# A two-layer Perceiver block on eight cores: row groups in the scan and the router, distances in halves, and two key weight slices on another queue

## The chip, the cores and the metric

The kernel runs on the 8 cores of one Trainium2 chip. Each core has its own engines: TensorE (PE, matrix products, with weight loads as PEld), VectorE (DVE), ScalarE (ACT), GpSimd (POOL) and SyncE (SP, which here only issues DMAs). The cores don't exchange anything: each takes one of the two batch elements and the numbers of its own 32 rows, computes most stages for all 128 rows of its batch element, and writes its own 32 rows at the end. The metric is the device time of the slowest core in microseconds (us). Cores 0 to 3 are one die, cores 4 to 7 the other.

## What is computed

x is 2 x 128 x 512, the context 2 x 2048 x 384, all float32. Six sublayers follow each other, each of the form x = x + f(layernorm(x)):

```python
x = x + L0_xattn(ln(x), ctx)   # 8 heads of 64, softmax over 2048 context rows
x = x + L0_attn(ln(x))         # gated linear attention, 16 heads: a scan over 128 steps
x = x + L0_ffn(ln(x))          # router: the 64 rows with the highest gate attend to each other, 16 heads of 32
x = x + L1_xattn(ln(x), ctx)   # one head of 512 over the context
x = x + L1_attn(ln(x))         # self-attention, scores dot^2 / (|q|^2 + |k|^2 - 2 dot + eps), 16 heads of 32
x = x + L1_ffn(ln(x))          # 16 experts with sigmoid gates
```

The three stages that the change touches most:

```python
# scan (L0_attn): state = state * g + k v^T ; out = q . state ; then a norm per head and a gate silu(x Wg + bg)
# router (L0_ffn): scores = q k^T / sqrt(32); softmax; times v; times gate
# self-attention (L1_attn): scores = dot*dot / (q_norm_sq + k_norm_sq - 2.0*dot + 1e-6) + causal mask
```

## The kernel before

Every engine has its own program, in an order written out by hand; the engines meet only at semaphores. Many matrix operands are full float32: one product then shows as two LDWEIGHTS and two MATMUL records in the trace; transposes and the split products (a high and a low part in fp32r) show as one record each. PE's stream is the backbone. `stay_warm(n, bank)` puts n products of the identity, whose result nobody reads, in places where PE would otherwise wait.

**Start** (`project_keys(0)`, from L1276 and L1301's helpers): PE waits for the identity, runs `stay_warm(14, 4)` (28 records), then turns (transposes) the first context slice, and alternates products of slice d with turning slice d + 1. The three context slices (128 columns of 512 context rows, in pieces of 512 bytes) are issued by SP one after the other (L421); the three 256 KB slices of the key weights Wk are issued by ACT (L644). DVE rounds each Wk slice to its high part (L906), takes the context's low part and the weights' low part (L887), in that order, slice by slice.

**Scan**: after the projections of q, gates, k and v, DVE forms `q_dec` (L1030) and from it `q_masked`, one copy of q for each of the 8 heads of a group with all other heads set to zero (four operations at L1036), and the decayed keys `k_dec[i]` for four time blocks (L1041). PE runs two gate tiles (products of 512 x 128 with Wg), then for each block two products `k_dec[i]` x `q_masked` over all 128 rows with 256 columns (16 records), the result of block i in a bank of its own. DVE multiplies each with the causal mask (`gprob_t`, L1054). PE then computes gate tile 2, the weighing of the centred values (L1276, `gprob_t`,`gv`, 32 records), the variances (`gsq`,`head_sum`), gate tile 3 between the two variances, and the output product with `gwo`. ACT makes the sigmoids (L698, L704, L705) and inverse deviations (L714, L715), lays the rows of X into two banks (`lay_rows(2, ...)`, L576 `PS<-X`), and DVE finishes with `gated` (L1061) and `scan_output` (L1068, L1070).

**Router**: the chosen rows' queries and keys are projected (`fw_q`, `fw_k`), copied by ACT (`f_qk`), turned by PE, and DVE copies the keys (`f_kt`, L1100) and makes masked queries for two heads a product (`f_qm`, L1101). `chosen_scores` is 4 products of 128 rows by 64 columns for each half (8 records). `shifted` (L1111, L1112) subtracts the maximum, ACT takes the exponential (L759), PE turns it (`turn_chosen_probs`), DVE and ACT copy it (`f_pt`, L1137 and L576), and `weigh_chosen` multiplies by the values in products over 64 rows each. `chosen_values` (products with `fw_v`) is laid between these steps.

**Self-attention**: queries for the core's 32 rows, keys for all 128, both turned; `a_kt` (L1214), squares on ACT (L809, L811), then on PE the query squares, the dot products and the key squares, all 512 columns wide, then the product for the values (`aw_v`). DVE copies the dots (`a_dot`, L1219), adds (`a_inv`, L1223); ACT takes Ln and Exp (L816, L817) for the reciprocal; DVE forms the scores and their maxima (L1227, L1228, L1230), and so on. The epsilon is put into the bank by a product of `dist_eps` while DVE takes the norm; `e_sel_raw` (the experts' selector, needed by the last stage) is turned just ahead of the attention's weighing.

Helpers: L1276 is the line of every product (`mm`), L1301 of every turn, L576 of every copy by ACT, L887 of every low part, L1886 of the experts' grouped products. `link` waits for the instruction just issued on the same engine.

## Time and profile before

| | us |
|---|---|
| median of 4 timed runs (256.89 to 257.73) | 257.2 |
| the profiled execution, its own time | 258.53 |
| its slowest core's span (core 7) | 256.4 |
| the other cores' spans | 254.2 to 256.2 |

So 2.1 us of the profiled execution lie outside the slowest core's span. A row of the timeline reads: start, duration, engine, line, operation, result and operands, how many were merged (x), and in brackets how long the engine had been idle and what ended that. A row of the chain of work reads: start, duration, engine and result. A row of the stretches view gives, for each stretch, the busy time and record count of each engine, then TensorE's granted clock (1.00 is full speed) and the DMA share. A row of a tile's view gives the count and durations.

### The profile page before, as it was taken

The numbers are of one execution on the slowest core, as the hardware profiler recorded it, in microseconds if no ns is written. First come the engines' busy times: TensorE is split into PE (matmuls) and PEld (weight loads), VectorE is DVE, ScalarE is ACT, GpSimd is POOL, SyncE is SP. The second block draws the span as 40 slices with busy tenths as digits, with TensorE's granted clock in tenths as the row PEclk, the third lists the DMA queues.
The fourth block names the chain that finished last, engine by engine and source line by source line (L and its number), as shares of the span: only waits on it lengthen the run. The fifth ranks groups of instructions, "written<-read, shape, count | busy, mean of one in ns | idle before, by whom it ended". The sixth has DMA issues, their size and how long they took to land.

```text
span 256.4 us, 4359 instructions; the slowest of 8 cores (254.2 to 256.4 us)
## 1 busy us (share of the span) xinstructions
PE 245.5 (96%) x1743; PEld 197.1 (77%) x1743; DVE 134.3 (52%) x277; ACT 117.1 (46%) x270; POOL 32.3 (13%) x41
## 2 busy tenths in 40 slices
PE   7999999999999999999999999899999998999996
PEld 7778888888887888888878966766688797684652
DVE  0579264555065686767507693635212552537432
ACT  2186456256352777666724438713322332126210
POOL 1000700000000000000925000194221000100000
PEclk9999999999999999999999999999799999999999
DMA  6995800000001300596899790550069689999100
GB/s 146 275 278 61 229 8 4 1 0 3 0 0 14 149 3 0 194 268 197 270 266 291 230 247 13 139 150 0 3 119 287 214 247 249 271 308 337 67 4 13
DMA packets 24036, 35.58 MB, mean 139 GB/s; under 512 B 4208, under 2 KB 10432, under 8 KB 24016
## 3 DMA queue, kind: packets, MB, share of 16 engines
q1 hardware_dynamic: 23584, 34.52, 47.0%
q10 hardware_dynamic: 432, 0.79, 1.2%
q8 instruction: 14, 0.23, 0.4%
q14 instruction: 6, 0.05, 0.1%
HBM read 35.24 MB, written 0.07 MB: 138 GB/s over the span
## 4 chain that ended last, share of the span: by engine, by line
PE 83%; DVE 7%; ACT 4%; DMA 3%; issue 2%; SPq 0%; DVEq 0%; ACTq 0%
PE PS L1276 69%; PE PS L1301 11%; PE PS L1886 3%; DMA ctx_in<-in_ctx 3%; DVE bn L871 1%; DVE XN L879 1%; DVE negmax L923 0%; ACT rstd L590 0%; DVE mv L873 0%; DVE xn_own L879 0%; ACT rstd L591 0%; ACT probs L627 0%; ACT c_p L782 0%; DVE gate_junk L1080 0%; DVE c_max L1157 0%
## 5 line engine op out<-in xcount | busy, mean ns | idle before, releaser
L887 DVE TENSOR_TENSOR kst<-PS,kst 64x512 fp32r<-64x512 f32 x32 | 22.0, 688 | 23.4 <-ACT kst L576 22.8
L576 ACT ACTIVATE kst<-PS 64x512 fp32r<-64x512 f32 x32 | 19.0, 594 | 13.1 <-PE PS L1276 12.7
L627 ACT ACTIVATE probs<-PS,negmax 128x512 f32<-128x512 f32 x32 | 21.6, 686 | 5.1 <-DVE negmax L926 5.1
L923 DVE TENSOR_REDUCE negmax<-PS 128x1 f32<-128x1024 f32 x16 | 19.2, 1218 | 2.0 <-PE PS L1276 2.0
L1276 PE MATMUL PS<-wkv_hi,ct_hi 128*128 128x512 f32 x48 | 19.1, 397 | 0.0
L1276 PE MATMUL PS<-wkv_lo,ct_hi 128*128 128x512 f32 x48 | 18.7, 390 | 0.0
L1276 PE MATMUL PS<-wkv_hi,ct_lo 128*128 128x512 f32 x48 | 18.7, 390 | 0.0
L1276 PE MATMUL PS<-ident 128*128 128x128 f32 x116 | 16.8, 295 | 1.6 <-POOL ident L509 1.6
L1276 PE MATMUL PS<-ct_hi,wkv_hi 128*128 128x512 f32 x48 | 18.0, 396 | 0.3 <-DVE wkv_lo L887 0.2
L1301 PE MATMUL PS<-ident,probs 128*128 128x128 f32 x128 | 18.1, 273 | 0.0
L1276 PE MATMUL PS<-ct_lo,wkv_hi 128*128 128x512 f32 x48 | 17.9, 394 | 0.0
L1301 PEld LDWEIGHTS PS<-ident,probs 128*128 128x128 f32 x128 | 15.2, 140 | 3.5 <-ACT probs L627 0.7
L554 POOL TENSOR_TENSOR cx_lo<-cx,cx_hi 128x1536 fp32r<-128x1536 f32 x4 | 13.7, 3438 | 33.1 <-DVE f_gate L1093 24.8
L1276 PEld LDWEIGHTS PS<-ident 128*128 128x128 f32 x116 | 15.6, 209 | 2.8 <-POOL ident L509 1.6
L1276 PE MATMUL PS<-ct_hi,wkv_lo 128*128 128x512 f32 x48 | 17.7, 389 | 0.0
L933 DVE COPY probs_t<-PS 128x512 f32<-128x512 f32 x16 | 10.9, 687 | 9.3 <-PE PS L1301 9.3
L1276 PE MATMUL PS<-probs_t,vx 128*64 128x128 f32 x256 | 15.7, 276 | 0.0
L576 ACT ACTIVATE vx<-PS 128x512 f32<-128x512 f32 x14 | 8.4, 601 | 15.7 <-PE PS L1276 15.7
L1276 PEld LDWEIGHTS PS<-probs_t,vx 128*64 128x64 f32 x256 | 13.8, 137 | 1.4 <-issue 1.3
L1276 PE MATMUL PS<-kst,q_hi 128*128 128x512 f32 x32 | 14.3, 447 | 0.4 <-ACT probs L627 0.4
L540 POOL CAST gwv_hi<-gwv 128x512 fp32r<-128x512 f32 x4 | 2.4, 611 | 90.7 <-DMA gwo<-in_L_attn_Wo 90.7
L576 ACT ACTIVATE probs_t<-PS 128x512 f32<-128x512 f32 x16 | 9.5, 602 | 8.1 <-PE PS L1301 8.1
(324 smaller groups left out, 492.5 us busy)
## 6 DMA issues: line engine op xcount, KB each, us to landing
e_val<-in_L_ffn_values SPq DMA_DIRECT2D x4, 1024.0 KB, 11.9
cx<-in_ctx SPq DMA_DIRECT2D x2, 1536.0 KB, 11.2
ctx_in<-in_ctx SPq DMA_DIRECT2D x3, 768.0 KB, 10.1
wq_x<-in_L_xattn_Wq SPq DMA_DIRECT2D x1, 1024.0 KB, 16.0
wo_x<-in_L_xattn_Wo SPq DMA_DIRECT2D x1, 1024.0 KB, 5.2
gwv<-in_L_attn_Wv SPq DMA_DIRECT2D x1, 1024.0 KB, 5.6
gwg<-in_L_attn_Wg SPq DMA_DIRECT2D x1, 1024.0 KB, 13.1
gwo<-in_L_attn_Wo SPq DMA_DIRECT2D x1, 1024.0 KB, 16.0
```

Source lines behind the costliest of these rows:

```text
L540: link(pool.tensor_copy(gwv_hi[:, k, :], gwv[:, k, :]))
L554: pool.tensor_tensor(cx_lo[:, here, :], cx[:, here, :], cx_hi[:, here, :].bitcast(F32), ALU.subtract).then_inc(cxlo_done, 1)
L576: return act.activation(out_ap, in_ap, ACT.Copy, scale=scale)
L627: act.activation(probs[:, j, :], PS[:, j, :], ACT.Exp, bias=negmax[:, n:n + 1], accum_out=sums[:, n, j:j + 1]).then_inc(exp_done, 1)
L871: ins = dve.bn_stats(bn[0:rows, c, :], PS[0:rows, ROW_BANKS[i][c], 0:W])
L879: dve.tensor_scalar(xn[:, half], PS[0:rows, ROW_BANKS[i][c], 0:W], mv[0:rows, 0:1], rstd[0:rows, :], ALU.subtract, ALU.mult).then_inc(xn_r ...
L887: return dve.tensor_tensor(out_ap, full, high.bitcast(F32), ALU.subtract)
L923: ins = dve.tensor_reduce(negmax2[:, n, i:i + 1], PS[:, 2 * i:2 * i + 2, :], AX.XY, ALU.max, negate=True)
L933: dve.tensor_copy(probs_t[n % 3][:, j, :], PS[:, TURN_BANKS[(NCH * n + j) % len(TURN_BANKS)], :]).then_inc(pt_dve, 1)
L1276: return pe.matmul(bank_ap, lhsT, rhs, start=first, stop=last)
L1301: return pe.transpose(out_ap, in_ap, ident[0:n, 0:n])
L1886: ins = pe.matmul(PS[tile(g, OWN), bank, 0:width], lhsT(g, k), rhs(g, k), start=k == 0, stop=k == slices - 1)
```

## The change

1. **Start.** Wk slices 1 and 2 are issued by SP, between the context slices, no longer by ACT, which issues slice 0 alone.
2. **Scan.** The eightfold masked q is gone. ACT makes two copies of `q_dec`, one with the odd and one with the even heads of 16 rows zero (`q_pair`, Identity with a scale per partition, a new sum `odd_even` made early). PE runs each block's product as 4 row groups of 32 rows (two heads each): 32 products of 32 rows by 64 columns in place of 8 of 128 rows by 256 columns; row group r writes bank r. They start after one gate tile instead of two; gate tiles 1, 2 and 3 follow them. DVE waits for all four blocks at once. The laying of X's rows moves from ACT to DVE.
3. **Router.** `f_kt` and `f_qm` are gone; ACT copies the turned queries and keys in one (`f_qkt`), and the scores are 8 products a half, each of 32 rows by 64 columns, at 4 row positions and 2 column positions. The scale 32^-0.5 moves into the exponential. The scores of half 0 stand earlier in PE's order and the values' products are dealt out anew.
4. **Self-attention.** Keys, dots, key squares and distances go in two halves of 256 columns; the query squares are 4 products of one column, whose sum comes in as a bias of Ln (then one Ln for each of the four tiles). The `dist_eps` product is gone, the selector is turned in its place, with 6 in place of 4 `stay_warm` products after it, and `own_rows_into` stands where two `stay_warm(1, ...)` were.

```diff
-SCAN_BANKS = (0, 2, 6, 1)
+ROW_GROUPS = 4
+GV_BANK = 6
 WK_BANKS = (7, 5, 1, 3)
+GATE_BANKS = (5, 5, 7, 6)
 ROW_BANKS = {1: (0, 2), 2: (1, 2), 3: (3, 6), 4: (3, 1), 5: (4, 7)}
...
         e_ps = sem("e_ps")
@@ -419,6 +427,9 @@
             for d in range(KC):
                 src = a["ctx_768"][0, 0:CH, tile_cols(d)].rearrange("(t p) d -> p t d", p=P)
                 sp.dma_start(ctx_in[0][:, :, tile_cols(d)], src).then_inc(ctx_first[d], 16)
+                if d + 1 < KC:
+                    sp.dma_start(wkv_raw[:, 0, d + 1, :], a["L0_xattn_Wk"][(d + 1) * P:(d + 2) * P, :]
+                                 ).then_inc(wk_in[d + 1], 16)
             wide(wkv_raw[:, 1, :, :], a["L0_xattn_Wv"], wv_in)
...
-            for d in range(KC):
-                act.dma_start(wkv_raw[:, 0, d, :], a["L0_xattn_Wk"][d * P:(d + 1) * P, :]).then_inc(wk_in[d], 16)
+            act.dma_start(wkv_raw[:, 0, 0, :], a["L0_xattn_Wk"][0:P, :]).then_inc(wk_in[0], 16)
...
+            act.wait_ge(own_ready, 6)
+            act.wait_ge(dq_done, 2)
+            for e in range(2):
+                act.activation(q_pair[:, e, :], q_dec[:, :], ACT.Identity, scale=odd_even[:, e:e + 1]).then_inc(qmask_done, 1)
...
             gate_exp(0, GU01_PS)
             link(gate_exp(1, GU01_PS))
             gate_sigmoid(0)
-            act.wait_ge(x_done, 2)
-            lay_rows(2, 1, 3)
             gate_exp(2, GU2_PS)
+            link(gate_exp(3, GU3_PS))
             square_weighed(0)
             square_weighed(1)
-            lay_rows(2, 0, 4)
             inverse_deviation(0)
-            link(gate_exp(3, GU3_PS))
             gate_sigmoid(1)
             inverse_deviation(1)
...
             for i, bank in enumerate((4, 0)):
                 act.wait_ge(f_ps, (FQK0_PS, FQK1_PS)[i])
                 copy(f_qk[:, HALVES[i]], PS[:, bank, 0:W]).then_inc(f_act, 1)
+                act.wait_ge(f_ps, (FQKT0_PS, FQKT1_PS)[i])
+                copy(f_qkt[:, PAIRS_OF_TILES[i], :], by_tile((5, 2)[i], 2)).then_inc(f_act, 1)
             for i in range(2):
                 here = slice(4 * i, 4 * i + 4)
                 act.wait_ge(fsub_done, i + 1)
-                act.activation(f_p[:, here, :], f_p[:, here, :], ACT.Exp).then_inc(fexp_done, 1)
+                act.activation(f_p[:, here, :], f_p[:, here, :], ACT.Exp, scale=MDH ** -0.5).then_inc(fexp_done, 1)
...
             for i, pair in enumerate(PAIRS_OF_TILES):
+                act.wait_ge(a_dve, (AK0_DONE, AK1_DONE)[i])
+                act.activation(a_k2[:, pair, :], a_kt[:, pair, :], ACT.Square).then_inc(a_act, 1)
+            act.wait_ge(a_dve, AQ2_DONE)
+            for i, pair in enumerate(PAIRS_OF_TILES):
+                act.wait_ge(a_dve, (ADOT0_DONE, ADOT1_DONE)[i])
+                act.activation(a_d2[:, pair, :], a_dot[:, pair, :], ACT.Square, scale=-0.5)
                 act.wait_ge(aden_done, i + 1)
-                link(act.activation(a_inv[:, pair, :], a_inv[:, pair, :], ACT.Ln))
+                for m in (2 * i, 2 * i + 1):
+                    ins = act.activation(a_inv[:, m, :], a_inv[:, m, :], ACT.Ln, bias=a_q2[:, m:m + 1])
+                link(ins)
                 act.activation(a_inv[:, pair, :], a_inv[:, pair, :], ACT.Exp, scale=-1.0).then_inc(ainv_done, 1)
...
-            link(dve.tensor_tensor(q_dec[:, :], PS[:, 4, 0:GF * P], dq[:, :], ALU.mult))
+            dve.tensor_tensor(q_dec[:, :], PS[:, 4, 0:GF * P], dq[:, :], ALU.mult).then_inc(dq_done, 1)
             dve.wait_ge(g_act, KSC_DONE)
             for i in range(NBLK):
-                if i % 2 == 0:
-                    for f in range(GF):
-                        cols = slice(f * P + BLK * i, f * P + BLK * (i + 2))
-                        dve.tensor_tensor(q_masked[:, :, cols], q_dec[:, cols].unsqueeze(1).to_broadcast([P, HPF, 2 * BLK]),
-                                          head16[:, :].unsqueeze(2).to_broadcast([P, HPF, 2 * BLK]), ALU.mult
-                                          ).then_inc(qmask_done, 1)
...
+            dve.wait_ge(gs_ps, NBLK)
             for i in range(NBLK):
                 n, t = BLK * (i + 1), slice(BLK * i, BLK * (i + 1))
-                dve.wait_ge(gs_ps, i + 1)
-                dve.tensor_tensor(gprob_t[0:n, :, t], PS[0:n, SCAN_BANKS[i], :].rearrange("p (h t) -> p h t", t=BLK),
-                                  upto[0:n, t].unsqueeze(1).to_broadcast([n, GH, BLK]), ALU.mult).then_inc(gpt_done, 1)
+                dve.tensor_tensor(gprob_t[0:n, :, t].rearrange("p (r g) t -> p r g t", r=ROW_GROUPS),
+                                  PS[0:n, 0:ROW_GROUPS, i * P:(i + 1) * P].rearrange("p r (g t) -> p r g t", t=BLK),
+                                  upto[0:n, t].unsqueeze(1).unsqueeze(1).to_broadcast([n, ROW_GROUPS, GH // ROW_GROUPS, BLK]),
+                                  ALU.mult).then_inc(gpt_done, 1)
...
+            gated(0)
+            dve.wait_ge(opened_ps, 4)
+            for c, half in enumerate(HALVES):
+                dve.tensor_copy(PS[:, ROW_BANKS[2][c], 0:W], X[:, half]).then_inc(laid_done, 1)
+            scan_output(0)
+            gated(1)
+            scan_output(1)
...
-            for i, bank in enumerate((5, 2)):
-                both = PAIRS_OF_TILES[i]
-                dve.wait_ge(f_ps, (FQKT0_PS, FQKT1_PS)[i])
-                dve.tensor_copy(f_kt[:, both, :], by_tile(bank, 2)[:, :, CAP:P]).then_inc(f_dve, 1)
-                dve.tensor_tensor(f_qm[:, both, :, :, :].rearrange("p m i h t -> p m (i h) t"),
-                                  by_tile(bank, 2)[:, :, 0:CAP].unsqueeze(2).to_broadcast([P, 2, HPT, CAP]),
-                                  head_scale[:, :].unsqueeze(1).unsqueeze(3).to_broadcast([P, 2, HPT, CAP]),
-                                  ALU.mult).then_inc(f_dve, 1)
...
+            for i, pair in enumerate(PAIRS_OF_TILES):
+                dve.wait_ge(a_ps, (AK0_PS, AK1_PS)[i])
+                dve.tensor_tensor(a_kt[:, pair, :], by_tile((3, 6)[i], 2),
+                                  a_bqk[:, KD + 2 * i:KD + 2 * i + 2].unsqueeze(2).to_broadcast([P, 2, P]), ALU.add
+                                  ).then_inc(a_dve, 1)
+
+            def take_dot(i):
+                dve.wait_ge(a_ps, (ADOT0_PS, ADOT1_PS)[i])
+                dve.tensor_copy(a_dot[:, PAIRS_OF_TILES[i], :], by_tile((7, 0)[i], 2)).then_inc(a_dve, 1)
+
+            def distances(i):
+                pair = PAIRS_OF_TILES[i]
+                dve.wait_ge(a_dve, (ADOT0_DONE, ADOT1_DONE)[i])
+                dve.wait_ge(a_ps, (ADEN0_PS, ADEN1_PS)[i])
+                dve.tensor_tensor(a_inv[:, pair, :], by_tile((2, 4)[i], 2), a_dot[:, pair, :], ALU.add
                                   ).then_inc(aden_done, 1)
+
+            take_dot(0)
+            dve.wait_ge(a_ps, AQ2_PS)
+            dve.tensor_scalar(a_q2[:, :], PS[:, 1, 0:KD], SQ_EPS, None, ALU.add).then_inc(a_dve, 1)
+            distances(0)
+            take_dot(1)
+            distances(1)
...
-            pe.wait_ge(wk_done, 4)
+            pe.wait_ge(g_act, KSC_DONE)
             def gate_tile(m):
                 return full_mm(PS[:, GATE_BANKS[m], tile(m % 2)], lambda k: gwg[:, k, tile(m)], lambda k: XT[:, k, :], KD)
 
             gate_tile(0)
-            gate_tile(1).then_inc(g_ps, 1)
+            pe.wait_ge(wk_done, 4)
             pe.wait_ge(x_done, 2)
-            pe.wait_ge(g_act, KSC_DONE)
+            pe.wait_ge(dq_done, 2)
+            pe.wait_ge(qmask_done, 2)
             for i in range(NBLK):
                 n = BLK * (i + 1)
-                pe.wait_ge(qmask_done, GF * (i // 2 + 1))
                 pe.wait_ge(kdec_done, i + 1)
-                if SCAN_BANKS[i] == 1:
-                    pe.wait_ge(gvc_done, 1)
                 for f in range(GF):
                     c = f * P + BLK * i
-                    ins = mm(PS[0:n, SCAN_BANKS[i], f * HPF * BLK:(f + 1) * HPF * BLK], k_dec[i][:, f, :],
-                             q_masked[:, :, c:c + BLK], True, True)
+                    for r in range(ROW_GROUPS):
+                        rows = tile(r, P // ROW_GROUPS)
+                        ins = mm(PS[0:n, r, i * P + 2 * BLK * f:i * P + 2 * BLK * (f + 1)],
+                                 k_dec[i][rows, f, :], q_pair[rows, :, c:c + BLK], True, True)
                 ins.then_inc(gs_ps, 1)
-            pe.wait_ge(gpt_done, NBLK - 2)
-            open_rows(2, 1)
+            gate_tile(1).then_inc(g_ps, 1)
             gate_tile(2).then_inc(g_ps, 1)
+            pe.wait_ge(gvc_done, 1)
+            gate_tile(3).then_inc(g_ps, 1)
             pe.wait_ge(gpt_done, NBLK)
             open_rows(2, 0)
+            open_rows(2, 1)
...
             variance(0)
-            gate_tile(3).then_inc(g_ps, 1)
             variance(1)
...
-                pe.wait_ge(f_dve, (FQM0_DONE, FQM1_DONE)[half])
+                pe.wait_ge(f_act, (FQKT0_DONE, FQKT1_DONE)[half])
                 for m in (0, 1):
-                    for i in range(2):
-                        ins = mm(PS[:, bank, tile(2 * m + i, CAP)],
-                                 f_qm[:, 2 * half + m, i, :, :].rearrange("p h t -> p (h t)"), f_kt[:, 2 * half + m, :],
-                                 True, True)
+                    for head in range(HPT):
+                        i, h = divmod(head, 2)
+                        rows = tile(head, MDH)
+                        ins = mm(PS[tile(h, CAP), bank + i, tile(m, CAP)], f_qkt[rows, 2 * half + m, 0:CAP],
+                                 f_qkt[rows, 2 * half + m, CAP:2 * CAP], True, True)
                 ins.then_inc(fs_ps, 1)
...
+            pe.wait_ge(f_act, FSELT_DONE)
+            chosen_scores(0, 3)
+            turn_queries_and_keys(1, 2)
             chosen_values((0,))
-            turn_queries_and_keys(1, 2)
-            chosen_scores(0, 7)
-            chosen_values((1,))
-            pe.wait_ge(f_act, FSELT_DONE)
-            chosen_scores(1, 3)
-            chosen_values((2, 3)).then_inc(f_ps, 1)
-            turn_chosen_probs(0, 0)
+            pe.wait_ge(x_done, 4)
+            chosen_scores(1, 0)
+            chosen_values((1, 2))
+            turn_chosen_probs(0, 7)
+            chosen_values((3,)).then_inc(f_ps, 1)
             turn_chosen_probs(1, 2)
...
-            mm(PS[:, 2, :], upto[:, 0:1].to_broadcast([P, P]), dist_eps[:, :].to_broadcast([P, D]), True, False)
-            stay_warm(4, 7)
-            pe.wait_ge(own_ready, 6)
+            pe.wait_ge(esel_in, 16)
+            for k in range(KD):
+                ins = turn(PS[:, 2, tile(k, EXP_N)], e_sel_raw[:, tile(k)])
+            ins.then_inc(e_ps, 1)
+            stay_warm(6, 7)
+            pe.wait_ge(own_ready, 5)
...
+            dot_products(0, 7)
             pe.wait_ge(a_act, AQM2_DONE)
+            pe.wait_ge(x_done, 8)
             for m in range(KD):
-                mm(PS[:, 2, tile(m)], query(a_qm2, m), quarter[:, :], False, False)
-            pe.wait_ge(a_dve, AK_DONE)
-            for m in range(KD):
-                ins = mm(PS[:, 7, tile(m)], query(a_qm, m), a_kt[:, m, :], True, True)
+                ins = mm(PS[:, 1, m:m + 1], query(a_qm2, m), quarter[:, 0:1], True, True)
             ins.then_inc(a_ps, 1)
-            pe.wait_ge(a_act, AK2_DONE)
-            mm(PS[:, 2, :], by_head, flat(a_k2[:, :, :]), False, True).then_inc(a_ps, 1)
+            key_squares(0, 2)
+            dot_products(1, 0)
+            key_squares(1, 4)
...
             turn_own_probs(0, 0)
-            stay_warm(1, 1)
+            pe.wait_ge(bias_added, 3)
+            own_rows_into(0)
             pe.wait_ge(a_dve, AV_DONE)
             pe.wait_ge(a_act, APT0_DONE)
             weigh_own(0)
             turn_own_probs(1, 2)
-            stay_warm(1, 3)
+            own_rows_into(1)
```

## Rows read from the trace of the kernel before

**Rows 1.** The page: engine totals, and the chain of work by engine.
```profile
PE 245.5 (96%) x1743; PEld 197.1 (77%) x1743; DVE 134.3 (52%) x277; ACT 117.1 (46%) x270; POOL 32.3 (13%) x41
...
PE 83%; DVE 7%; ACT 4%; DMA 3%; issue 2%; SPq 0%; DVEq 0%; ACTq 0%
```

**Rows 2.** Spans and mean granted clocks of two cores.
```profile
core 5: 255.1 us, clock 1.000
...
core 7: 256.4 us, clock 0.993
```

**Rows 3.** Start on core 0, timeline of PE: identity products, turning of slice two.
```profile
1.57 6.24 PE L1276 MATMUL PS<-ident 128*128 128x128 f32 x28 [1.57 <-POOL ident L509]
...
9.97 0.60 PE L1301 MATMUL PS<-ident,ctx_in 128*128 128x128 f32 x4
```

**Rows 4.** Start on core 7, the same view.
```profile
9.18 0.66 PE L1301 MATMUL PS<-ident,ctx_in 128*128 128x128 f32 x4 [0.45 <-DMA ctx_in<-in_ctx]
```

**Rows 5.** Scan, timeline of core 7: masked queries, gates, scores, masks, weighing.
```profile
145.83 1.29 DVE L1036 TENSOR_TENSOR q_masked<-q_dec,head 128x512 f32<-128x512 f32 x2
...
146.09 1.95 PE L1276 MATMUL PS<-XT,gwg 128*128 128x128 f32 x16
...
147.97 4.08 PE L1276 MATMUL PS<-q_masked,k_dec 128*32 128x256 f32 x16
...
150.72 2.46 DVE L1054 TENSOR_TENSOR gprob_t<-PS,upto 32x512 f32<-32x512 f32 x4
...
153.55 1.08 PE L1276 MATMUL PS<-gprob_t,gv 128*32 128x128 f32 x32
```

**Rows 6.** Scan's end, the same view: gate tile 3's exponential.
```profile
156.39 0.37 ACT L698 ACTIVATE gsig<-PS,g_nbg 128x128 f32<-128x128 f32 x1
```

**Rows 7.** Router, timeline of core 7: masked queries, turn, scores, maximum, values, weighing.
```profile
169.90 0.68 DVE L1101 TENSOR_TENSOR f_qm<-PS,head_scale 128x512 f32<-128x512 f32 x1
...
171.15 0.44 PE L1301 MATMUL PS<-ident,f_qk 128*128 128x128 f32 x2
171.32 0.97 PEld L1276 LDWEIGHTS PS<-f_kt,f_qm 128*128 128x128 f32 x8
171.43 1.00 PE L1276 MATMUL PS<-f_kt,f_qm 128*128 128x64 f32 x8
...
172.94 1.10 PE L1276 MATMUL PS<-f_kt,f_qm 128*128 128x64 f32 x8
...
174.09 0.42 DVE L1111 TENSOR_REDUCE f_max<-PS 128x4 f32<-128x256 f32 x1 [0.74 <-PE PS L1276]
...
175.33 0.37 ACT L576 ACTIVATE f_v<-PS 128x256 f32<-128x256 f32 x1
...
176.12 1.11 PE L1276 MATMUL PS<-f_v,f_pt 64*128 64x64 f32 x16 [0.20 <-DVE f_pt L1137]
```

**Rows 8.** Router's end on core 0, PE's timeline.
```profile
178.90 1.95 PE L1276 MATMUL PS<-fw_o,f_ot 128*64 128x256 f32 x16
180.78 0.70 PE L1276 MATMUL PS<-X,ident 128*128 128x256 f32 x2
181.40 0.70 PE L1276 MATMUL PS<-f_y,f_selt 64*128 64x256 f32 x4
182.04 1.16 PE L1276 MATMUL PS<-ident 128*128 128x128 f32 x8
```

**Rows 9.** The same place on core 7: PE's timeline, then the stretch 179 to 180.
```profile
178.58 3.61 PE L1276 MATMUL PS<-fw_o,f_ot 128*64 128x256 f32 x16
...
179.00:180.00 1.00, 1.00 (x8) 0.74 (x6) 0.00 (x0) 0.00 (x0) 0.00 (x0) 0.50 0.00 0
```

**Rows 10.** Self-attention, timeline of core 7: second half of the keys, scores, second maximum.
```profile
225.79 2.03 PE L1276 MATMUL PS<-XT,aw_k 128*128 128x128 f32 x16
...
232.18 0.43 DVE L1227 TENSOR_TENSOR a_p<-a_d,a_inv 128x256 f32<-128x256 f32 x1 [0.60 <-ACT a_inv L817]
...
234.34 0.42 DVE L1230 TENSOR_REDUCE a_nmax<-a_p 128x2 f32<-128x256 f32 x1
```

**Rows 11.** The selector's DMA, from its tile's view: issue at 204.0, then time to landing.
```profile
L479 SPq DMA_DIRECT2D e_sel_raw<-in_L_ffn_expert_sel x1: 501/501/501, 204.0 to 204.0; - x1
...
DMA to landing us min/median/max: 7.8/7.8/7.8
```

106 lines of the change are left out of this document (48 added, 58 removed).

## The prediction, made before the changed kernel was run

> **What bounds the kernel.** I read the page first. PE is busy for 96% of the span and carries 83% of the chain of work, the rest being short hops over DVE and ACT [rows 1]. So a change pays where it takes records off PE's stream, or shortens a hop on which PE waits. Second, the cores: core 5, the last of those whose clock stayed at 1.000, ends at 255.1; core 7, the profiled one, at 256.4 with a mean clock of 0.993 [rows 2]. The timelines show where: the 16 records with fw_o take 3.61 us on core 7, at a granted clock of 0.50 (the 1.2 GHz level) [rows 9], and 1.95 us on core 0 [rows 8], so the fall costs 1.66 us; before it PE had run the short 64-row products and turns. The median 257.2 fits a run without it: 255.1 + 2.1 us outside the span. I therefore add my terms to 257.2; against the profiled 258.53 the same terms apply, and its fall stays or goes by luck. Third, the timelines of the four places touched.
>
> **Start.** On core 0 the identity products last until 7.81, and slice two is turned at 9.97 with no DMA named before it [rows 3]. On core 7 the second slice came late, 0.45 us of idle PE [rows 4]. The old order had two queues share the DMA engines, so moving Wk slices 1 and 2 behind context slice 0 lets that slice land sooner, and SP's later issues (context slices, Wv, chunk 1) move back by up to two issues of about 0.5 us. The slowest of eight cores is usually one with late identity products like 0 and 5, where it is worth nothing: **-0.1 us**, between -0.45 (core 7's stall) and +0.5 (a second slice later by one issue).
>
> **Scan.** The products of scores are 16 records in 4.08 us, 0.25 us each [rows 5]. After, they are 64 records of 64 columns. No row shows four row groups, so bounds: 8 records of 128 rows by 64 columns take 0.97 us, 0.12 each, which is the pace of their weight loads [rows 7], which would be 7.7 us if groups don't overlap. Over 64 rows, two groups at once, 16 take 1.03 us (176.12 until the next product), 0.064 each [rows 7]: 4.1 us. The nearest row for two groups is f_y with f_selt: 4 records over 64 rows take 0.70, as long as 2 over 128 rows just ahead of them [rows 8], so groups with banks of their own do run abreast. Four column groups run abreast too: 32 records of 128 columns in 1.08 us, 0.034 each [rows 5]. I take 0.03 each for four row groups, by that row: 1.9 us, between 1.5 and 7.7. On DVE the four masked queries of 0.65 us go, on which the products waited; in their place come two ACT operations, taken at 0.42 us each (f_v, as wide, takes 0.37 [rows 7]), after q_dec (145.8): done at about 146.8, before gate tile 0 ends at 147.05 (half of 1.95 after 146.09) [rows 5].
>
> Now the order: scores 147.05 to 148.95; three gate tiles of 0.98 until 151.9. DVE starts its masks when its centred values and all four blocks are there, about 149.1, and needs 2.46: 151.5. So the gates end last and hide DVE's wait for all blocks. Two openings of rows follow, 0.35 us; weighing starts at about 152.2, against 153.55: **-1.35**. At the end, gate tile 3's exponential (156.39, 0.37 us) stood between the inverse deviation and the sigmoid [rows 6]; it now runs ahead of the squares, and the chain weighing to output product gets shorter by it: **-0.35**. ACT's two layings go to DVE, 0.84 us, where DVE waits for the squares anyway (cover: without it they would cost the same 0.84). Sum for the scan **-1.7**.
>
> A change of form costs something. Leaving the 64-row form, the identity products start 0.64 us after f_y's start though 2 x 0.215 is 0.43 (0.215 for 256 columns: fw_o's 16 records, two abreast, in 1.95 less a tail of 0.2) [rows 8]: 0.21 a change, and my 0.03 for a record instead of the 0.023 that 1.5 us would mean covers two of these in the scan. The Trainium skill's TensorEngine Tiling (Array Packing), Key Properties, says that changing the tiling mode drains TensorE; that agrees with the 0.21 us, and by it alone each of the four changes of form around and within the scores could cost 0.21, 0.84 us in all, where I count two: 254.3 in place of 253.9.
>
> **Router.** The hop from turned queries to scores loses f_kt and f_qm (0.68) on DVE and gains one copy of about 0.38 on ACT. Half 0's scores now run at 170.5, straight after the projections, 0.4 to 0.6 us in place of 1.00; half 1's queries are turned by 171.6, copied by 172.0, and their scores run at about 172.1 instead of 172.94, so the second maximum is read at 172.95 instead of 174.09 [rows 7]. Then the line turns: exponential, turn, f_pt, and the copy of the values f_v now follows the last of chosen_values at about 174.8 and ends at 175.2, where it ended at 175.70 [rows 7]. Weighing at about 175.25 instead of 176.12. **-1.0**, between -0.4 (f_v late, half the records abreast) and -1.4. ACT's extra copies delay nothing: ACT was idle there.
>
> **Self-attention.** The keys' second half ends on PE at 227.8 [rows 10]. Then, at 0.12 a record of 128-column weights [rows 7], come the first dots (4 records, until 228.3) and the query squares (8 records, 229.3; one column or 128, the weights cost the same), and at 0.215 a record the key squares (229.7). Adding on DVE 0.42, two Ln of some 0.35, one Exp of 0.42 and the hops between bring the first reciprocal to about 231.45. The first score product moves from 232.18 to about 231.5, the second maximum from 234.34 to about 233.85, since DVE works through both halves and ACT's second reciprocal (about 232.95) stays where it was: it comes behind a square, two Ln and an Exp more on ACT [rows 10]. **-0.5**, between 0 and -0.8. The dist_eps product and stay_warm lay in the norm's shadow: 0. The selector, now awaited at 218 ahead of everything on PE, landed at 204.0 + 7.8 = 211.8 [rows 11]: 6 us early, so the new wait costs nothing.
>
> Sum: -0.1 - 1.7 - 1.0 - 0.5 = -3.3, so 257.2 - 3.3 = **253.9**.
>
> **Rivals.**
> (a) The clock falls on some core in most executions. For it: it fell on the profiled core after a lull of small products [rows 9], and the change takes full-height products out of the router and moves gate tiles 2 and 3 out of the scan's end, so that PE there only has weighing and two variances for 3.6 us. Against: core 0 held it through the same products [rows 8], core 5 through the whole run [rows 2]. Price: one fall, 1.65: 255.55.
> (b) Only two row groups run abreast (by 176.12's row): scan scores 4.1 in place of 1.9, router 0.4 later: 253.9 + 2.2 + 0.4 = 256.5, no change. Against it: the four column groups' row.
> (c) The slower side: row groups don't overlap at all, each record paying 0.12. It decides from about 0.08 a record up: 64 x 0.05 = 3.2 more in the scan, and the router's gain half gone. At 0.12: scan scores 7.7, so +5.8, router +1.0: 253.9 + 6.8 = 260.7; with lighter weight loads for the short blocks perhaps 258.5. Against it: f_y and f_selt [rows 8].
> (d) The one queue delivers the small pieces later than two did, PE idle for up to 1 us at the start: 254.9.
>
> **Chances.** Forecast 0.56, (a) 0.20, (b) 0.10, (c) 0.05, (d) 0.05, others 0.04. Forecast's own range from its terms: 252.7 to 254.9. To hold 8 in 10 it reaches to (a) and (d) and leaves out (b) and (c): **252.7 to 255.8**. A measurement here can tell about 0.3%, 0.77 us, from no change: faster by more (under 256.4) are the forecast, (a), (d) and part of the others: 0.86; within it most of (b): 0.07; slower 0.07.
>
> **What would show it.** In the scan: 64 score records within about 2 us, from 147 on; the weighing starting 6 us after GV's last product instead of 7.5; no ACT work on gates after the squares. If the records take over 4 us, (b) or (c). In the router: second maximum about 1.1 us nearer to the selection, and f_v the last thing that weighing waits for. In self-attention: DVE's first score product some 0.7 us nearer to a_qm, the second maximum 0.5. At the start: no DMA wait ahead of slice two. A clock below 1.00 on a core in the stretches of the scan's end or after the router's weighing would be (a). The prediction is wrong if PE, rid of these records, waits for a DVE or ACT step that I have placed beside it.

## The result, and the profile after

The time falls from 257.2 to **253.4 us**: the ratio to the kernel before is 0.9853, with a 95% interval of 0.9836 to 0.987 (253.0 to 253.8 us). The forecast was 253.9. One thing has to be known to read these numbers: in 10 of the 13 recorded executions of the changed kernel (and in all 6 of a later repeat) two or more neighbouring cores ran from about 160 us to the end at a granted clock of 0.81, which takes 263 to 265 us; the ratio and all stages below are from the other executions and cores, and the cause of that clock stays open.

The profiled execution has such cores, 2 and 3; of the other six, these two carry the readings (core, span, mean granted clock):

```profile
core 0: 251.2 us, clock 1.000
...
core 7: 251.4 us, clock 1.000
```

Before, core 0 took 255.0 and core 7 256.4, of which 1.65 was a fall of the clock [rows 2, 9]. The page's totals and the chain by engine, after, for core 0:

```profile
PE 240.2 (96%) x1807; PEld 195.4 (78%) x1807; DVE 131.7 (52%) x274; ACT 118.8 (47%) x276; POOL 32.3 (13%) x41
...
PE 86%; DVE 8%; ACT 4%; issue 2%; POOL 0%; DVEq 0%; ACTq 0%; POOLq 0%
```

Against [rows 1] PE has 64 records more and 5.3 us of busy time less (that row is of core 7, with its 1.65 us at half clock), still 96% of a shorter span: PE remained the bound, and its work shrank with the span.

**Where the time went** is read best at one row that every stage has, the first statistics that DVE takes of the new rows (`bn`). Timeline of DVE on core 0, before (start, duration, engine, line, operation):

```profile
134.68 0.86 DVE L871 BATCH_NORM_STATS2 bn<-PS 128x6 f32<-128x256 f32 x2 [0.79 <-PE PS L1276]
160.75 0.43 DVE L871 BATCH_NORM_STATS2 bn<-PS 128x6 f32<-128x256 f32 x1 [1.22 <-PE PS L1276]
182.14 0.76 DVE L871 BATCH_NORM_STATS2 bn<-PS 128x6 f32<-128x256 f32 x2 [3.72 <-PE PS L1276]
216.76 0.86 DVE L871 BATCH_NORM_STATS2 bn<-PS 128x6 f32<-128x256 f32 x2 [2.87 <-PE PS L1276]
239.83 0.85 DVE L871 BATCH_NORM_STATS2 bn<-PS 32x6 f32<-32x256 f32 x2 [0.71 <-PE PS L1276]
```

and after, the same core:

```profile
134.76 0.86 DVE L888 BATCH_NORM_STATS2 bn<-PS 128x6 f32<-128x256 f32 x2 [0.79 <-PE PS L1297]
158.78 0.43 DVE L888 BATCH_NORM_STATS2 bn<-PS 128x6 f32<-128x256 f32 x1 [1.23 <-PE PS L1297]
179.12 0.76 DVE L888 BATCH_NORM_STATS2 bn<-PS 128x6 f32<-128x256 f32 x2 [3.71 <-PE PS L1297]
213.72 0.86 DVE L888 BATCH_NORM_STATS2 bn<-PS 128x6 f32<-128x256 f32 x2 [2.87 <-PE PS L1297]
235.99 0.85 DVE L888 BATCH_NORM_STATS2 bn<-PS 32x6 f32<-32x256 f32 x2 [0.71 <-PE PS L1297]
```

Differences of neighbouring rows are the stages. They repeat within 0.03 us on every core whose clock stays at 1.00, far finer than the time of a whole execution does:

| stage (core 0) | before | after | change | forecast |
|---|---|---|---|---|
| start and first cross-attention | 134.68 | 134.76 | +0.08 | -0.1 |
| scan | 26.07 | 24.02 | -2.05 | -1.7 |
| router | 21.39 | 20.34 | -1.05 | -1.0 |
| second cross-attention | 34.62 | 34.60 | 0 | 0 |
| self-attention | 23.07 | 22.27 | -0.80 | -0.5 |
| experts, end of the span | 15.2 | 15.2 | 0 | 0 |

(The expectations below count the router from the norm's second statistics, 159.65 after: 19.47 us is its 20.34.)

**Scan**, timeline of core 0, after, the answer to [rows 5]:

```profile
146.29 0.91 ACT L709 ACTIVATE q_pair<-q_dec,odd_even 128x256 f32<-128x256 f32 x2
146.48 1.05 PE L1297 MATMUL PS<-XT,gwg 128*128 128x128 f32 x8
...
147.46 1.76 PE L1297 MATMUL PS<-q_pair,k_dec 32*32 32x64 f32 x64
...
149.15 2.94 PE L1297 MATMUL PS<-XT,gwg 128*128 128x128 f32 x24
149.35 2.47 DVE L1066 TENSOR_TENSOR gprob_t<-PS,upto 32x512 f32<-32x512 f32 x4 [0.69 <-PE PS L1297]
...
151.88 0.50 PE L1297 MATMUL PS<-ct_hi 128*128 128x256 f32 x2
...
152.31 1.08 PE L1297 MATMUL PS<-gprob_t,gv 128*32 128x128 f32 x32
```

The thing to see is PE without a gap: one gate tile (146.48), 64 score records from 147.46 until 149.15, so 1.69 us or 0.026 each, three gate tiles until 151.88, two openings, the weighing. Beside it lie both things that could have held PE: ACT's two copies end at 147.20, 0.26 before the scores want them, and DVE's four masks end at 151.82, 0.06 before the gate tiles do. The weighing starts 17.55 us after the first statistics; before it was 19.19 (153.55 [rows 5] less 134.36, core 7's own first statistics): -1.64.

**Router**, the answer to [rows 7], the same core:

```profile
168.95 0.46 PE L1297 MATMUL PS<-f_qkt 32*64 32x64 f32 x16
169.07 0.38 ACT L587 ACTIVATE f_qk<-PS 128x256 f32<-128x256 f32 x1 [0.64 <-PE PS L1297]
...
169.51 0.44 PE L1322 MATMUL PS<-ident,f_qk 128*128 128x128 f32 x2
...
170.51 0.46 PE L1297 MATMUL PS<-f_qkt 32*64 32x64 f32 x16
...
170.90 1.08 PE L1297 MATMUL PS<-fw_v,f_xt 128*64 128x256 f32 x8
171.03 0.42 DVE L1121 TENSOR_REDUCE f_max<-PS 128x4 f32<-128x256 f32 x1 [0.66 <-PE PS L1297]
...
172.98 0.38 ACT L587 ACTIVATE f_v<-PS 128x256 f32<-128x256 f32 x1 [0.62 <-PE PS L1297]
...
173.42 1.11 PE L1297 MATMUL PS<-f_v,f_pt 64*128 64x64 f32 x16
```

A half's scores are 16 records, in place of 8 in 1.0 us. The second half's take 0.39 us until the next product (170.51 to 170.90). The first half's are followed by a turn after 0.56 us, but that turn waits for ACT's copy `f_qk`, which ends at 169.45. The weighing starts 0.06 us after `f_v`, the copy of the values: it is now the last thing that it waits for.

**Self-attention**, the answer to [rows 10]: first score product and second maximum.

```profile
226.96 0.42 DVE L1248 TENSOR_TENSOR a_p<-a_d,a_inv 128x256 f32<-128x256 f32 x1 [0.33 <-ACT a_inv L837]
...
229.21 0.42 DVE L1251 TENSOR_REDUCE a_nmax<-a_p 128x2 f32<-128x256 f32 x1
```

Counted from the stage's first statistics (213.72) they come at 13.24 and 15.49; before, at 14.07 and 16.23 (core 7's began at 218.11). **Start**: on core 0 the identity products end and slice two is turned as before (10.07 against 9.97 [rows 3]). On core 7 PE now waits 1.18 us for the first slice, until 7.52. Core 0 turns its own at 7.70, behind its identity products, so core 7 is hardly later at the first statistics: 134.95 against 134.76.

### The profile page after: what moved, and what is told of

It is laid out like the page before. It is cut to its first block, busy times and chain, and to the rows that moved or that the text cites. A ratio compares the mean times of both kernels' runs of the same rounds, so it can differ in the third digit from the quotient of the medians.

```text
span 261.5 us, 4490 instructions; the slowest of 8 cores (249.8 to 261.5 us)
## 1 busy us (share of the span) xinstructions
PE 252.5 (97%) x1807; PEld 203.3 (78%) x1807; DVE 131.9 (50%) x274; ACT 118.8 (45%) x276; POOL 32.5 (12%) x41
## 4 chain that ended last, share of the span: by engine, by line
PE 92%; DVE 3%; ACT 2%; issue 1%; POOL 0%; ACTq 0%; POOLq 0%; DVEq 0%
PE PS L1297 77%; PE PS L1322 12%; PE PS L1918 4%; DVE bn L888 1%; DVE negmax L940 0%; ACT probs L638 0%; DVE gate_junk L1098 0%; DVE ct_lo L904 0%; DVE wkv_lo L904 0%; ACT ct_hi L587 0%; DVE XN L896 0%; ACT grs L729 0%; DVE mv L890 0%; ACT grs L730 0%; DVE x_own L1292 0%
## 5 line engine op out<-in xcount | busy, mean ns | idle before, releaser
L1297 PE MATMUL PS<-ident 128*128 128x128 f32 x116 | 18.4, 319 | 1.6 <-POOL ident L520 1.6
L1297 PEld LDWEIGHTS PS<-ident 128*128 128x128 f32 x116 | 17.1, 230 | 2.6 <-POOL ident L520 1.6
L1322 PEld LDWEIGHTS PS<-ident,probs 128*128 128x128 f32 x128 | 15.2, 140 | 3.8 <-ACT probs L638 0.9
```

Of the source, the lines that this page charges most:

```text
L1297: return pe.matmul(bank_ap, lhsT, rhs, start=first, stop=last)
L1322: return pe.transpose(out_ap, in_ap, ident[0:n, 0:n])
```

## The experiments

### Each part alone

Four kernels, each the kernel before with one part of the change as the diff shows it (the scan's and the router's parts, made alone, keep both `head_scale` and `odd_even` where one of them would otherwise be missing).

> The kernel before, and of the change only the start: Wk slices 1 and 2 issued by SP between the context slices. My theory, now that the after trace is read: nothing on the slowest core, 0 us (257.2, 256.9 to 257.6), since on cores with identity products until 7.8 us slice one and two are there anyway; no DMA wait named ahead of the turns of slice two on any core. The rival (d) of the prediction: small pieces later, up to 1 us slower (258.2), with a DMA wait ahead of the turn of slice one on several cores.

> The kernel before, and of the change only the scan (row groups, two copies of q, one gate tile ahead and three behind, gate tile 3's exponential early, rows laid by DVE). My theory: all of the 2.05 us by which the stretch from the second to the fourth norm's first statistics got shorter in the after trace comes from here: 257.2 - 2.05 = 255.15 (254.8 to 255.6), 64 score records in 1.7 us. The rival, that the scan's gain in the after trace needs another part (the router's frees its banks, say) or that it is partly luck of the core: 255.9 or more.

> The kernel before, and of the change only the router. My theory: the 1.05 us that the router's stretch lost in the after trace: 256.15 (255.8 to 256.6). Weighing starts straight after the copy of the values, about 14.6 us after the norm's first statistics in place of 15.7. A rival: that a fall of the clock to 0.50 behind the router's short products takes its gain back on some core, 1.65 us: then 257.8.

> The kernel before, and of the change only self-attention (halves, query squares as a bias, no product of the epsilon, selector early). My theory: the 0.8 us of the after trace: 256.4 (256.0 to 256.8). A rival: that part of the 0.8 came with the other parts; then the stage takes 22.5 us or more from norm to norm in place of 22.3, and the time is 256.7 or more.

| part alone | time | ratio, 95% interval | its stage on core 0 |
|---|---|---|---|
| start | 257.1 | 0.9997 (0.9983 to 1.001) | 133.92 to the first statistics |
| scan | 255.6 | 0.9941 (0.9923 to 0.9959) | 24.03 |
| router | 256.1 | 0.9956 (0.994 to 0.9971) | 20.34 |
| self-attention | 256.4 | 0.997 (0.9958 to 0.9983) | 22.28 |

Each part brings its stage to the very number that it has in the whole change, and leaves every other stage as before: 26.07, 21.39, 34.6 and 23.07. The parts are independent, and their stages add up: 2.05 + 1.05 + 0.79 = 3.9 us. Start gives nothing, and no core names a DMA ahead of slice two with this part alone; one of eight names it ahead of slice one:

```profile
7.54 0.66 PE L1303 MATMUL PS<-ident,ctx_in 128*128 128x128 f32 x4 [0.42 <-DMA ctx_in<-in_ctx]
```

The scan alone held a surprise: stage -2.05, time only -1.5. Its twelve executions fall into two groups. Five in which no core's mean clock is under 0.999 average 254.95, which is 257.1 - 2.15; in seven at least one core has 0.993, and they average 256.1. A mean of 0.993 is a fall of the clock for two or three us. Where that happens is seen in the trace of the kernel with gate tile 3 late (below), whose core 2 has it: timeline of PE, then the stretches 178 to 180 (last columns: granted clock, DMA share, GB/s).

```profile
178.12 3.58 PE L1287 MATMUL PS<-fw_o,f_ot 128*64 128x256 f32 x16
```

```profile
178.00:179.00 1.00, 0.91 (x7) 0.66 (x8) 0.00 (x0) 0.28 (x1) 0.00 (x0) 0.63 0.00 0
179.00:180.00 1.00, 1.00 (x8) 0.74 (x6) 0.00 (x0) 0.00 (x0) 0.00 (x0) 0.50 0.00 0
```

It is the prediction's rival (a), at its place and its price: the router's stage there takes 23.01 us in place of 21.39, 1.62 more [rows 9]. The kernel before had such a core in 8 of 78 executions, the scan alone in 7 of 12, the two variants of it with a moved gate tile in 4 of 10 and 5 of 9. Without the scan's part it was 0 of 12 for the start, 0 of 7 for the router and 0 of 12 for self-attention, but 3 of 10 and 2 of 10 for the variants of start and self-attention below. Why the scan's part makes it likelier was not tried.

### Do the row groups run abreast?

The same 32 products and banks, but all of one row group before the next:

```diff
-            for i in range(NBLK):
-                for f in range(GF):
-                    for r in range(ROW_GROUPS):
+            for r in range(ROW_GROUPS):
+                for i in range(NBLK):
+                    for f in range(GF):
```

> The kernel with only the scan's part of the change, but the 32 products in another order: all eight of row group 0, then all eight of row group 1, and so on, so that a record's neighbours nearly always sit in the same row group. My theory, that the 0.026 us a record come from neighbours in different row groups running abreast: each record then pays at least 0.05, by the weight and column pace of short products (0.064 where two groups share, 0.12 alone), so the 64 records take 3.5 to 7.7 us in place of 1.7 and the stage from norm to norm 25.8 to 30 us in place of 24.03; time 257.0 or more. The rival, that a record of 32 rows and 64 columns is cheap whatever its neighbours: 1.7 us again, 24.03, 255.2 to 255.6.

Measured: 264.2 us, ratio 1.0274 (1.0243 to 1.0305); stage 31.93 to 33.4 us, above the 25.8 to 30 expected. The timeline of core 0, then stretches in the scores:

```profile
147.41 7.64 PE L1287 MATMUL PS<-q_pair,k_dec 32*32 32x64 f32 x64
...
154.99 5.01 PE L1287 MATMUL PS<-XT,gwg 128*128 128x128 f32 x24
```

```profile
148.00:149.00 1.00, 1.00 (x12) 0.91 (x9) 0.60 (x1) 0.00 (x0) 0.00 (x0) 1.00 0.10 24
...
153.00:154.00 1.00, 1.00 (x8) 0.88 (x7) 0.00 (x0) 0.00 (x0) 0.00 (x0) 0.50 1.02 387
```

The same 64 records take 7.58 us. At full clock, on core 0, the first 48 take 4.89 us (147.41 to 152.30), so one starts every 0.10 us; in the order of the change it was 0.026, a quarter of it. The first row group's 16 records alone take 1.63 us (147.41 to 149.04), about what all 64 take when they are dealt over the four groups. A record lasts as long in both orders (median 243 ns on core 0); only the distance between starts differs. So the forecast's cheapness of short products is not in their size: it is in the neighbour being in another row group. In this run neighbours of one group also write the same bank, which it doesn't tell apart; but in the router's scores two row groups share a bank, in different partitions, and 16 records take 0.39 us all the same.

The order costs a second time: on all eight cores the granted clock fell to 0.50, between 148.8 and 152.6 us, while PE was busy with these products, and stayed there through most of the gate tiles (24 records in 4.76 us, 154.99 to 159.75, for 2.73). Four cores had it for 6.8 us, and their stage takes 31.9 to 32.0; the four that had it for 10.2 us take 33.4. The rival, cheap whatever the neighbours, is out.

### What hides DVE's masks?

Two variants of the scan alone. In the first, gate tile 1 goes ahead of the scores again:

```diff
             gate_tile(0)
+            gate_tile(1).then_inc(g_ps, 1)
...
-            gate_tile(1).then_inc(g_ps, 1)
             gate_tile(2).then_inc(g_ps, 1)
```

> The kernel with only the scan's part of the change, but gate tile 1 again ahead of the scores. My theory, that the three gate tiles behind the scores are what hides DVE's wait for all four blocks (masks end at 151.82, gates at 151.88): scores and masks move back by one gate tile, 0.91 us, and PE waits about 0.85 us ahead of the openings of the rows; stage 24.03 + 0.9 = 24.9 us, time 256.1 to 256.5. The rival, that PE's sum of records alone sets the weighing's start: 24.03, 255.2 to 255.6.

Measured: stage 24.90 on core 0 (24.94 at most elsewhere), ratio 0.9976 (0.995 to 1.0001). PE now waits where the forecast had it covered:

```profile
149.03 2.47 DVE L1059 TENSOR_TENSOR gprob_t<-PS,upto 32x512 f32<-32x512 f32 x4 [1.57 <-PE PS L1287]
...
151.56 0.50 PE L1287 MATMUL PS<-ct_hi 128*128 128x256 f32 x2 [0.68 <-DVE gprob_t L1059]
```

PE did the same records and the stage is 0.87 us longer, as expected (24.9). The order is worth 0.87 of the scan's 2.05, and PE's sum of records alone doesn't set the weighing.

In the second, gate tile 3 and its exponential go back to where they were:

```diff
             gate_tile(2).then_inc(g_ps, 1)
             pe.wait_ge(gvc_done, 1)
-            gate_tile(3).then_inc(g_ps, 1)
...
             variance(0)
+            gate_tile(3).then_inc(g_ps, 1)
             variance(1)
...
-            link(gate_exp(3, GU3_PS))
             square_weighed(0)
             square_weighed(1)
             inverse_deviation(0)
+            link(gate_exp(3, GU3_PS))
             gate_sigmoid(1)
```

> The kernel with only the scan's part of the change, but gate tile 3 back between the two variances and its exponential back behind the first inverse deviation. My theory (the prediction's term of 0.35 us for the exponential, and the masks ending with the gates): the weighing starts where it did, since PE now waits 0.9 us for DVE's masks, and the chain behind it gets 0.2 to 0.35 us longer, because the second sigmoid comes late for the output product: stage 24.25 to 24.4 us, time 255.5 to 255.9. A rival, that PE's stream is the bound and the exponential is off the chain: weighing 0.9 us earlier, stage 23.1, time 254.4. Another, that neither matters: 24.03.

Measured: stage 24.50 (24.49 to 24.52 on eight cores), ratio 0.9948 (0.9928 to 0.9968). The openings wait 0.78 us for DVE, and the second gated output comes late for the output product:

```profile
151.50 0.47 PE L1287 MATMUL PS<-ct_hi 128*128 128x256 f32 x2 [0.78 <-DVE gprob_t L1059]
...
157.13 0.43 DVE L1077 TENSOR_TENSOR gyt<-guo,grs 128x256 f32<-128x256 f32 x1
157.62 1.99 PE L1287 MATMUL PS<-gwo,gyt 128*128 128x256 f32 x8 [0.21 <-DVE gyt L1077]
```

Gate tile 3 ahead of the weighing costs nothing there, since DVE ends no sooner: without it the weighing starts even 0.07 us later (17.64 us after the first statistics on core 0, for 17.57). The two moves together cost 0.47, more than the 0.2 to 0.35 expected. Most of it comes from the exponential: the second sigmoid ends 0.42 us later behind the weighing's start, and the second half of the output product starts 2.18 us behind the first half (155.44 to 157.62), where it was 1.80 with the scan alone. No run moved the exponential without the gate tile.

### Fewer identity products at the start

The start alone, with `stay_warm(14, 4)` made `stay_warm(10, 4)`.

> The kernel with only the start's part of the change, and ten identity products at the head in place of fourteen (20 records for 28). My theory, that on the slowest cores the head is held by identity products at the low clock (28 records of 0.11 to 0.21 us, until 7.5 to 7.8 us) and not by the context slice (there at 6.5 to 7.5): the first turn of slice one on the slowest core comes at 6.9 to 7.2 in place of 7.5 to 7.8, and the time is 0.3 to 0.6 us shorter: 256.6 to 256.9. The rival, that the slices land too late or that the clock rises later by as much: 257.2, with idle PE ahead of the first turn on several cores; or slower, if the projections then run at the low clock: 257.5 or more.

Measured: 256.9 us, ratio 0.9998 (0.9973 to 1.0024), nothing. Four of eight cores now name the first slice:

```profile
7.09 0.66 PE L1303 MATMUL PS<-ident,ctx_in 128*128 128x128 f32 x4 [1.42 <-DMA ctx_in<-in_ctx]
```

In the two profiled executions the slowest core's first turn moved from 7.54 to 7.09, and its first statistics from 134.62 to 134.17; the ratio shows nothing of it. Seven of its ten executions had no core at 0.993 or less; they average 256.94, those of the kernel before beside them 257.08. That is less than can be told apart, so my theory of 0.3 to 0.6 is not borne out: behind the identity products, nearly at the same height, lies the landing of the slices. The start's part of the change moves neither.

### Self-attention's narrow query squares

Self-attention alone, its query squares 128 columns wide again:

```diff
-                ins = mm(PS[:, 1, m:m + 1], query(a_qm2, m), quarter[:, 0:1], True, True)
+                ins = mm(PS[:, 1, tile(m)], query(a_qm2, m), quarter[:, :], True, True)
```

> The kernel with only self-attention's part of the change, but the four products of the query squares again 128 columns wide (each column the same sum; DVE takes the first of each). My theory (the prediction's sentence that one column or 128 cost the same, since 128 columns of weights are loaded either way): stage 22.27 again, at most 0.05 more, time 256.1 to 256.6. The rival, that the narrow products are a good part of the 0.3 us by which self-attention gained more than I had forecast: 8 records at 0.05 us more each, stage 22.5 to 22.7, time 256.7.

Measured: 22.27 us for the stage, as with one column, ratio 0.9974 (0.9957 to 0.9991). On core 0, with 128 columns the eight records take 0.89 us until the key squares (226.40 to 227.29), with one column 0.81 (226.68 to 227.49): 0.11 against 0.10 each, near the 0.12 at which I had priced both.

### A version that goes further

The scan's profile after has PE idle for 1.10 us ahead of the second variance, while two openings of rows stand in front of the weighing. So they change places, and DVE lays the rows between its two steps of the first output; the router's last slice of values goes ahead of the first turn:

```diff
             pe.wait_ge(gpt_done, NBLK)
-            open_rows(2, 0)
-            open_rows(2, 1)
...
             variance(0)
+            open_rows(2, 0)
+            open_rows(2, 1)
             variance(1)
...
-            chosen_values((1, 2))
+            chosen_values((1, 2, 3)).then_inc(f_ps, 1)
             turn_chosen_probs(0, 7)
-            chosen_values((3,)).then_inc(f_ps, 1)
```

> The kernel after, with two more edits, which its trace suggests. In the scan the two openings of rows (0.43 us) move from ahead of the weighing to behind the first variance, where PE is idle 1.1 us, and DVE lays the rows between its two steps of the first scan output. In the router the last slice of the values goes ahead of the first turn of the probabilities. My theory: the weighing was held equally by the gate tiles (end 151.88) and DVE's masks (151.82), so it starts at once when they end, 0.43 us earlier, and all behind it too: stage of the scan 24.02 - 0.43 = 23.6 us; the router 19.47 - 0.1 = 19.35. Time 253.4 - 0.5 = 252.9 (252.4 to 253.3). The rival, that the laying of the rows, now behind the openings on DVE, delays the first gated output: then the scan's stage stays at 24.0 to 24.3.

Measured: 253.8 us, ratio 0.9866 (0.9842 to 0.9889); scan 23.76, router 20.37, 0.03 us longer than after in place of 0.1 shorter. Core 0:

```profile
149.79 2.47 DVE L1066 TENSOR_TENSOR gprob_t<-PS,upto 32x512 f32<-32x512 f32 x4 [0.69 <-PE PS L1298]
...
152.46 1.08 PE L1298 MATMUL PS<-gprob_t,gv 128*32 128x128 f32 x32
...
172.61 0.38 ACT L587 ACTIVATE f_v<-PS 128x256 f32<-128x256 f32 x1
173.03 0.42 DVE L1148 COPY f_pt<-PS 128x256 f32<-128x256 f32 x1 [0.44 <-PE PS L1323]
...
173.61 1.11 PE L1298 MATMUL PS<-f_v,f_pt 64*128 64x64 f32 x16 [0.46 <-DVE f_pt L1148]
```

In the scan 0.26 of the 0.43 came: DVE's masks end at 152.26 and the weighing starts 0.20 behind them, where the openings started 0.06 behind them in the change. These 0.14 us are seen on PE: its last gate record starts at 152.25 and the weighing 0.20 us behind it, where in the change the openings started 0.06 us behind the last gate record (151.82). In the router the wait changed sides: `f_v` is ready at 172.99, and now the turned probabilities are late. The time missed the 252.4 to 253.3 expected; in two of the four executions the clock also fell at the router's end, and on the profiled core 4 that stage takes 22.02 us for 20.37. The router's edit was taken out, and the rest run beside the changed kernel itself:

> The kernel after, unchanged, beside the next one on the same chip. Expected: the four stages as before, 24.02, 19.47, 34.6 and 22.27 us on every core whose clock stays at 1.000, and a time of 253.4 (253.0 to 254.2), depending on when the slowest core gets through its start (first statistics between 133.6 and 134.8 so far).

> The kernel after with the openings of rows behind the first variance, the router as in after. My theory, after the run with both edits: the scan's stage is 23.75 us, not the 23.6 that I had forecast, since the weighing now starts 0.2 us behind DVE's last mask; the router's is 19.47 again, since the values' last slice pays where it stood (19.51 with the edit). Together 0.27 us less than after on a core: time 253.1 (252.7 to 253.9), which these rounds can hardly tell from the run beside it. The rival, that the start's spread or a fall of the clock on one core eats it: equal times with the stages 0.27 shorter.

The changed kernel measured 264.5 us, ratio 1.0298 (1.0274 to 1.0322); the one with the late openings, on the same chip, **253.2 us**, ratio 0.9839 (0.9823 to 0.9855), in all five executions between 253.0 and 253.6. The expectation of 253.4 for the repeat missed: not one of its six executions kept all its cores out of the low clock named at the top, and 1.0298 is what that clock makes of the change. Its scan and its start are as before (24.03 and 134.43 on core 0); the stretches of that core, around the place where the clock goes:

```profile
159.00:160.00 1.00, 1.00 (x10) 0.97 (x9) 0.64 (x2) 0.43 (x1) 0.00 (x0) 1.00 0.00 0
160.00:161.00 1.00, 0.98 (x8) 0.77 (x6) 0.97 (x3) 0.61 (x3) 0.00 (x0) 0.82 0.22 63
```

Nothing that was run says why. One of the eleven executions of the kernel before on this chip has two such cores too (267.5 us, cores 0 and 1 at a mean of 0.933). The kernel with the late openings does the same work up to there, but for two products a microsecond apart, and is 0.28 us shorter in the scan; neither in its five executions nor in the four with both edits did a core go to 0.81. So the change as it stands took 262.9 us or more in 16 of 19 executions, longer than the kernel before, and the one with the late openings is the version to use.

## Why the prediction held, and where it missed

**The total** was 253.9, measured 253.4, inside the range of 252.7 to 255.8 and faster as given at 0.86 (its own chances add up to 0.85 at most). Of the 3.3 us forecast 3.8 came, and the 0.5 that it was short of comes from three of its terms. No rival had the clock of 0.81, so the account holds for the executions without it.

**Start, -0.1: measured 0**, in the whole change (134.76 against 134.68) and alone (0.9997). The step that a core with late identity products gains nothing holds. Rival (d)'s wait is there, 1.18 us on core 7 ahead of the first slice, but behind the other cores' identity products it costs at most 0.2 us (134.95 against 134.76).

**Scan, -1.7: measured -2.05.** The mechanism holds in each step: the scores start after one gate tile, ACT's copies are there (I had 146.8, it is 147.20, still ahead), the gate tiles end with DVE's masks, the exponential is off the chain. The mis-sized term is the weighing's start, forecast -1.35, measured -1.64. A score record was taken at 0.03 us, from four column groups' row, and is 0.026: 0.2 us less for 64. Three gate tiles were taken at 0.98 each, and in a row they take 2.73, not 2.94: the 0.98 was half of a duration that runs to the end of the last record, not to the start of the next. The rest of the stage gave 0.41 for the exponential's 0.35; putting it and gate tile 3 back cost 0.47.

**A change of form** between products of whole and of part height was put at 0.21 us, two of them in the scan. PE's timeline of core 0, after, at the records that run at 147.50 and at 149.18:

```profile
147.25 0.28 PE L1297 MATMUL PS<-XT,gwg 128*128 128x128 f32 x1
147.46 0.26 PE L1297 MATMUL PS<-q_pair,k_dec 32*32 32x64 f32 x4
...
148.93 0.29 PE L1297 MATMUL PS<-q_pair,k_dec 32*128 32x64 f32 x4
149.15 0.38 PE L1297 MATMUL PS<-XT,gwg 128*128 128x128 f32 x1
```

The last gate record is followed after 0.20 us, where gate records start 0.11 apart (24 in 2.73), so entering costs 0.09. The last four score records are followed after 0.22, where such fours start 0.11 apart, so leaving costs 0.11. That is half of what I read from [rows 8]. Within the scores the blocks differ in the rows of their output (32, 64, 96 and 128), and the same 0.11 is paid from the first block to the second and from the second to the third (0.16 and 0.17 between fours, for 0.06), nothing from the third to the fourth. All four together are 0.4 us, contained in the 0.026 a record except for entering: my two changes of 0.21 gave the right sum by luck.

The Trainium skill, TensorEngine Tiling (Array Packing), Key Properties, says that changing the mode drains TensorE and that different tiles can load weights and multiply in parallel. The trace agrees with both: 0.09 to 0.11 us at a change, and 0.026 against 0.10 us a record. Priced at my 0.21 and four times, the first would have given 254.3.

**Router, -1.0: measured -1.05**, and `f_v` is the last wait of the weighing, as forecast. The second maximum came 1.41 us nearer (171.03 less 158.78 is 12.25, before 174.09 less 160.43, 13.66), where I had 1.1. That surplus is lost again at `f_v`: the forecast line turns there.

**Self-attention, -0.5: measured -0.80.** The first score product was put 0.7 nearer and came 0.83 nearer; the second maximum was put 0.5 nearer and came 0.74 nearer. The step that failed is ACT's second reciprocal, which "stayed where it was". I had left 1.50 us between the two reciprocals, for a square, two Ln and an Exp; it was 1.34, and the first came 0.13 early. ACT's timeline on core 0 with this part alone:

```profile
229.79 0.40 ACT L821 ACTIVATE a_d<-a_dot 128x256 f32<-128x256 f32 x1
230.09 0.68 ACT L824 ACTIVATE a_inv<-a_inv,a_q 128x128 f32<-128x128 f32 x2
...
230.80 0.42 ACT L826 ACTIVATE a_inv<-a_inv 128x256 f32<-128x256 f32 x1
```

The four end 1.43 us after the first starts. The two Ln (the merged row) each start 0.3 us behind the operation ahead, before that one's 0.40 are over; only the Exp, which waits for both, pays a whole step. The second reciprocal came 0.25 earlier than before: 14.55 us after the statistics, for 14.80.

**Rival (a)**, a fall of the clock behind the router's short products, is real, and neither of the two reasons that I gave for it is borne out. The router's products alone don't bring it (0 of 7 executions), the scan's part does (7 of 12). The gate tiles that leave the scan's end are not shown to be the reason either: with gate tile 3 put back it came in 5 of 9. The three executions from which the change's time is taken are without it. But the change with both later edits had it in 2 of 4, and the repeat's profile has it on cores 4 and 6, whose router takes 24.03 us for the other cores' 22.75.

**Rivals (b) and (c)**, two groups abreast or none, are refuted as such, and the run with the groups in turn shows what (c) would have cost. I had priced 0.12 us a record, 7.7 us of scores, 5.8 more in the stage. The scores took 7.58 us, but that agreement is partly luck: at full clock it was 0.10 a record, 6.5 us for 64 (an estimate from the first 48), and the rest came from the fall of the clock. That fall I had left out; with it on the gate tiles too, the stage got 7.9 to 9.4 us longer, not 5.8.

## What to carry to other kernels

Products with few rows are cheap only if neighbours in PE's order sit in different row groups: make the group the innermost loop, with outputs apart (a bank for each group in the scan, half of a bank's partitions in the router), and check it by the distance between starts (0.026 against 0.10 us), not by a record's duration. Price each stage from one recurring row, such as a norm's first statistics: it repeats within 0.03 us, while the time of an execution varies by 0.5 us with the start of the slowest of eight cores. Before PE work that waits for nothing (openings, later tiles) is placed, look at what ends beside it: an operation is free in front of a wait and costs its length behind it, and moving it shows the next wait, 0.06 us away here.

## What the runs showed of the hardware that I had not expected

- Part-height products that all sit in one row group took the granted clock down to 0.50 on every core, with PE busy all the time, and it stayed there through most of the 24 full records that followed. The same products dealt over four groups, over in 1.69 us, didn't.
- A change between products of whole and of part height costs 0.09 to 0.11 us between starts; so did two of the three changes in the number of output rows within the row groups.
- An operation of ACT on 128x256 takes 0.40 to 0.42 us, but the next one starts 0.3 us behind it if it doesn't wait for its result.
